# Stacking the heads of both row halves with one transfer per copy, in a cross-attention and mixture-of-experts kernel

### What does this kernel compute?

```python
# x: (8, 256, 256), ctx: (8, 256, 256), mask: (8, 256)
q, k, v = layernorm(x) @ Wq, ctx @ Wk, ctx @ Wv          # 16 heads of depth 16
scores = q_h @ k_h.T / 4 - (1 - mask) * 1e9 - (1 - tril) * 1e9
x = x + tanh(g_xattn) * concat(softmax(scores) @ v_h)
# experts: 8, hidden 512, the top 2 per token, weights by softmax over the two logits
z = layernorm(x)
x = x + tanh(g_ffn) * sum_e weight_e * ((silu(z @ W1[e]) * (z @ W2[e])) @ W3[e])
```

### Which lines change?

Before, each copy was written by two transfers of 128 KB, one for each parity: 64 rows of 2 KB are read and 16 neighbouring rows of the stack are written. Now one transfer of 256 KB per copy reads all 128 rows of a part and writes every fourth row of the stack, beginning at the number of the copy: 32 rows in all. The four copies of a head's rows are therefore interleaved in the stack, in q and k alike, so that the matmul sums the same products in another order. In a round 8 transfers take the place of 16. For the first batch, 6 of the 16 were issued by GpSimd; now SyncE issues all. The count of the semaphores and the waits of TensorE and of the first weight load follow.

```diff
-        STACK = 16 * 2 * 4
-        Q_POOL, K_POOL = 16 * 2, 16 * 4
+        STACK = 16 * 4
...
-        def stack(engine, parities, dst, parts, copies, part, done):
-            for parity in parities:
-                for r in copies:
-                    rows = slice(64 * parity + DEPTH * r, 64 * parity + DEPTH * (r + 1))
-                    engine.dma_start(dst[rows, :, :].bitcast(fp32).rearrange("p i s -> p (i s)"),
-                                     parts[part][64 * parity:64 * (parity + 1), :, :].bitcast(fp32)
-                                     .rearrange("p k s -> p (k s)")).then_inc(done, 16)
+        def stack(engine, dst, parts, copies, part, done):
+            for r in copies:
+                engine.dma_start(dst[r:P:4, :, :].bitcast(fp32).rearrange("p i s -> p (i s)"),
+                                 parts[part][:, :, :].bitcast(fp32).rearrange("p k s -> p (k s)")).then_inc(done, 16)
...
-                    parities = range(2) if now else range(1)
                     passed(k_upper, b + 2)
-                    stack(sp, parities, k_stack[1 - par], k_parts, (0, 2), 0, k_stacked)
+                    stack(sp, k_stack[1 - par], k_parts, (0, 2), 0, k_stacked)
                     passed(k_out, b + 2)
-                    stack(sp, parities, k_stack[1 - par], k_parts, (1, 3), 1, k_stacked)
+                    stack(sp, k_stack[1 - par], k_parts, (1, 3), 1, k_stacked)
...
                     passed(q_upper, b + 2)
-                    stack(sp, parities, q_stack[1 - par], q_parts, (0, 1), 0, q_stacked)
+                    stack(sp, q_stack[1 - par], q_parts, (0, 1), 0, q_stacked)
                     passed(q_out, b + 2)
-                    stack(sp, range(2), q_stack[1 - par], q_parts, (2, 3), 1, q_stacked)
+                    stack(sp, q_stack[1 - par], q_parts, (2, 3), 1, q_stacked)
...
-                        sp.wait_ge(q_stacked, STACK - Q_POOL)
+                        sp.wait_ge(q_stacked, STACK)
...
-                    if not now:
-                        pool.wait_ge(k_upper, 1)
-                        stack(pool, (1,), k_stack[0], k_parts, (0, 2), 0, k_stacked_pool)
-                        pool.wait_ge(k_out, 1)
-                        stack(pool, (1,), k_stack[0], k_parts, (1, 3), 1, k_stacked_pool)
-                        pool.wait_ge(q_upper, 1)
-                        stack(pool, (1,), q_stack[0], q_parts, (0, 1), 0, q_stacked_pool)
...
-                    pe.wait_ge(q_stacked, STACK * b + STACK - Q_POOL)
-                    pe.wait_ge(k_stacked, STACK * b + STACK - K_POOL)
-                    pe.wait_ge(q_stacked_pool, Q_POOL)
-                    pe.wait_ge(k_stacked_pool, K_POOL)
+                    pe.wait_ge(q_stacked, STACK * (b + 1))
+                    pe.wait_ge(k_stacked, STACK * (b + 1))
```

More of the change, by code:

```diff
@@ L218, in flamingo_moe @@
         q_stacked, k_stacked = sem("q_stacked"), sem("k_stacked")
-        q_stacked_pool, k_stacked_pool = sem("q_stacked_pool"), sem("k_stacked_pool")
         v_full, v_out = sem("v_full"), sem("v_out")
```

### Where does the old version spend its time?

One profiled execution on the slowest core, in us unless ns is written; L12 is line 12 of the kernel. 1 busy time (PEld: TensorE's weight loads), 2 busy tenths in 40 slices (PEclk: granted clock), 3 DMA queues, 4 the chain that ended last, 5 costly groups with the idle time before them and its releaser, 6 DMA issues.

```text
span 540.6 us, 9617 instructions
## 1 busy us (share of the span) xinstructions
PE 483.6 (89%) x2722; PEld 328.8 (61%) x2723; DVE 285.0 (53%) x934; ACT 233.5 (43%) x522; POOL 159.7 (30%) x159
## 2 busy tenths in 40 slices
PE   6669798989898989898769999999999999999981
PEld 5546576757575767665658465665666566566650
DVE  4058697969696978798592232233233223223330
ACT  2148587868677767786100222222222222222220
POOL 4320111102020201100165034434443443443422
PEclk9969899989898999999995999999999999999996
DMA  4979698988979696921100022322232232233321
GB/s 133 156 192 129 185 141 223 133 214 129 225 111 230 98 214 110 171 86 36 41 0 29 21 40 39 45 52 39 40 57 39 39 49 48 39 47 50 40 30 19
DMA packets 37415, 50.24 MB, mean 93 GB/s; under 512 B 4944, under 2 KB 24016, under 8 KB 37392
## 3 DMA queue, kind: packets, MB, share of 16 engines
q1 hardware_dynamic: 24752, 34.23, 33.3%
q0 software_dynamic: 7824, 11.15, 13.2%
q10 hardware_dynamic: 4816, 4.59, 2.9%
HBM read 23.73 MB, written 9.44 MB: 61 GB/s over the span
## 4 chain that ended last, share of the span: by engine, by line
PE 55%; DMA 13%; DVE 12%; SPq 7%; issue 6%; POOL 3%; ACT 1%; POOLq 0%; DVEq 0%; ACTq 0%
PE bank L1138 25%; PE bank L1154 12%; DMA q_stack<-q_parts 10%; SPq L292 6%; DVE probs L685 3%; PE bank L1001 3%; PE bank L1147 3%; PE bank L929 3%; PE bank L1015 2%; PE bank L988 2%; DMA out_rows<-y,scatter_row 2%; DVE probsT L693 2%; PE bank L1128 2%; POOL x_res L409 1%; PE bank L917 1%
## 5 line engine op out<-in xcount | busy, mean ns | idle before, releaser
L1138 PE MATMUL bank<-w_sb,rowsT 128*128 x312 | 147.3, 595 | 0.8 <-ACT rowsT L602 0.7
L524 ACT ACTIVATE probs<-probs,neg_max 128x256 f32<-128x256 f32 x256 | 113.5, 502 | 8.7 <-DVE neg_max L685 8.2
L685 DVE CUSTOM_DVE_ANT_0 probs<-bank,penalty 128x256 f32<-128x256 f32 x256 | 95.6, 418 | 36.9 <-PE bank L988 23.1
L880 DVE TENSOR_TENSOR hid<-bank,sig 128x512 f32<-128x512 f32 x39 | 27.0, 692 | 148.1 <-ACT sig L594 148.1
L462 POOL DMA_INDIRECT out_rows<-y,scatter_row x39 | 61.9, 1587 | 128.9 <-DVE y L887 119.9
L602 ACT ACTIVATE rowsT<-bank 128x256 f32<-128x256 f32 x39 | 15.0, 384 | 157.0 <-PE bank L1128 157.0
L1138 PEld LDWEIGHTS bank<-w_sb,rowsT 128*128 128x128 f32 x312 | 55.5, 190 | 43.3 <-issue 41.8
L1001 PE MATMUL bank<-ident,probs 128*128 128x128 f32 x512 | 81.0, 284 | 0.0
L1154 PE MATMUL bank<-w_sb,hidT 128*128 x312 | 73.7, 380 | 0.9 <-ACT hidT L598 0.9
L1001 PEld LDWEIGHTS bank<-ident,probs 128*128 128x128 f32 x512 | 60.9, 146 | 17.9 <-issue 10.7
L1154 PEld LDWEIGHTS bank<-w_sb,hidT 128*128 128x128 f32 x312 | 56.4, 190 | 7.7 <-issue 1.6
(11 more groups left out here) (135 smaller groups left out, 506.6 us busy)
## 6 DMA issues: line engine op xcount, KB each, us to landing
w_sb<-in_L_ffn_W SPq DMA_DIRECT2D x24, 512.0 KB, 7.5
q_stack<-q_parts SPq DMA_DIRECT2D x62, 128.0 KB, 5.0
k_stack<-k_parts SPq DMA_DIRECT2D x60, 128.0 KB, 5.2
out_rows<-x_res SPq DMA_DIRECT2D x8, 256.0 KB, 2.9
xn_rows<-xn_b SPq DMA_DIRECT2D x8, 256.0 KB, 5.4
c_in<-in_ctx ACTq DMA_DIRECT2D x7, 256.0 KB, 2.7
x_in<-in_x ACTq DMA_DIRECT2D x7, 256.0 KB, 7.7
mask_in<-in_mask_BxS_ik ACTq DMA_DIRECT2D x7, 128.0 KB, 8.0
```

The source lines that it names most:

```text
L524: ins = act.activation(probs[:, n % NSM, t, :], probs[:, n % NSM, t, :], ACT.Exp, bias=neg_max[:, n % NSM, t:t + 1], scale=-1.0)
L685: ins = dve.tensor_tensor_reduce(out=probs[:, n % NSM, t, :], in0=score_bank(b_par, n)[:, t * S:(t + 1) * S], in1=penalty[b_par][:, t, :], ...
L1138: ins = pe.matmul(dst[par][:, :], rowsT[:, par, k * P:(k + 1) * P], w[:, bass.ds(e * (KC * H) + k * H, H)], start=k == 0, stop=k == KC - 1)
```

### What were the times without the change?

| | us |
|---|---|
| median of 3 runs (543.37 to 549.0) | 546.85 |
| the profiled execution's own time | 542.34 |
| its span | 540.6 |
| PE busy | 483.6 |
| DVE busy | 285.0 |
| ACT busy | 233.5 |
| POOL busy | 159.7 |

### What did the forecast say?

TensorE's waits for the q stack, with full DMA engines, were taken as all the change could win: 13 us in seven later rounds plus 8 to 9 in the first batch, 22 of 546.85 us, giving 525 us, between 515 and 539.

### Faster or slower?

The edit saved 6.4% of the run time.

The changed kernel takes 511.45 us (median of 4 runs, 510.11 to 513.72), the kernel before, in runs beside it, 546.95 us. The ratio is 0.9362, with a 95% interval of 0.93 to 0.9423: 35.5 us less by the medians, where 22 were forecast and 515 was the lower bound. The profiled execution took 510.11 us, its span 508.3.

What follows compares the result with a forecast made beforehand.

Steps and rivals of the forecast that it cites:

- What bounds the kernel: Up to 257 us: TensorE waits 24.0 us over 8 round starts for the q stack; DMA engines full at 110 to 131 GB/s.
- The issue of half as many transfers: SyncE's q issues each round: four take about half of eight's 5.46 us, so the last leaves some 2.5 us earlier.
- The reason for the low rate: Stack writes: 32 rows spread over all 128 near the weights' 384 GB/s; 1 MB of q takes 3 to 5 us, not 8.
- The first batch: First round's wait for the q stack: 8 to 9 of 9.3 us won, as GpSimd's slow transfers go and the queue empties sooner.
- GpSimd's transfers: First batch: their removal named, with the queue emptying sooner, as reason for winning 8 to 9 us; no size of its own.
- The seven later rounds: TensorE's q stack waits of about 2.1 us at each later round's start: nearly all won, 7 times about 1.9, 13 us.
- the hold-up by VectorE: In place of the q stack waits, VectorE may hold a round up a little; no size given.
- The strongest way to the other side: SBUF-to-SBUF copies slow as such, or worse with every fourth row: rounds wait 1 us longer, 553 us; slower by over 1%: 0.04.

### Why the direction was right and the size too small

**The main cause.** The copies that stack the heads ran at a third of the DMA engines' rate because each wrote neighbouring rows of SBUF; written to every fourth row, the same bytes go at 393 GB/s in place of about 130. With transfers equal in number, size (128 KB), order and issuer, the kernel took 542.75 us with 16 neighbouring rows in each and 511.82 us with every fourth row. The changed kernel took 511.45 us against 546.95.

**What bounds the kernel: right.** I had named TensorE's wait for the q stack at each round's start, 24.0 us in all, and DMA engines that are full at 110 to 131 GB/s. In the changed kernel that wait is absent from TensorE's list.

**The issue of half as many transfers, said to free the last one 2.5 us earlier: right in the trace, worth little.** Four issues took 2.52 us, eight 5.46. But 256 KB transfers to 32 neighbouring rows, issued as quickly, left the kernel at 542.23 us against 544.71. Issue time was not what the wait hung on: the engines' queues were full, and an earlier issue only waits longer in them (7.0 us to landing, where the changed kernel has 2.5).

**The reason for the low rate, "one writes only 16 neighbouring rows; one that writes 32 rows spread over all 128 should come nearer to the rate of the weights": right in its effect, too coarse as a rule.** The measured rates at a DMA share near or little below 1 are 115 GB/s for 16 neighbouring rows, 127 for 32 neighbouring rows, 132 for 32 rows two apart over half the stack, 240 for 16 rows four apart over half of it (at a share of 0.92), and 393 for 32 rows four apart over all of it. At a step of one, twice the rows bring 115 to 127; the step of four alone doubles the rate, and only with it do the longer transfers over the whole stack add more.

The Trainium skill, page "SBUF — State Buffer", section "Door 1: The DMA port swizzle (why `[64,N]` ≈ `[32,N]`)", says that DMA bandwidth depends on how many of 16 ports the partitions reach, four neighbouring partitions lying on the same one. By its map 16 neighbours reach 4 ports, about 109 GB/s by an estimate from its 27.2 GB/s each, 32 neighbours, every second row of one half or every fourth row of one half 8 ports and 218 GB/s, and every fourth row of all 128 reaches all 16 and 436. The traces come near it for 16 neighbours (115), every fourth row of one half (240) and every fourth row of all (393). They differ for 32 neighbours and for every second row, where 127 and 132 were measured and not 218; the measurement decides. Why two apart is as bad as one apart, no run here shows: which engine writes which row at which moment isn't in the trace.

**The first batch, forecast at 8 to 9 us: nearly right.** From the first k issue to the first scores it took 9.3 us and not 19.2, 9.9 less. That GpSimd's transfers cost there was wrong as a main reason: with all from SyncE but to neighbouring rows the kernel kept a wait of 9.2 us there, and took 542.75 us against 544.71.

**The seven later rounds, forecast at 13 us: the step that failed.** From first to last scores the gain was 18.3 us. I had said that what the change can win lies in the waits alone, and had held the rest of the round to be unchanged. But only 9.5 of the 18.3 us are idle time of TensorE; the other 8.8 are products that run faster, 1584 of them in 187.7 us in place of 196.5. In the kernel before, the granted clock is at 1.2 GHz from 26 to 36 us, behind the first batch's long wait, and for some 3 us after five of the seven later waits (0.57 is the mean from 143 to 146 us), each time after TensorE had stood idle. From 115 to 118 us, at the low clock, a score product takes 578 ns on average and one with the identity 435; from 108 to 110 us, at 2.4 GHz, they take 330 and 280. In the changed kernel the low clock is left in one place of the rounds up to 208 us, from 27 to 31 us. That the idle time is the cause is shown by the kernel before with TensorE kept busy in the waits by products of no use, transfers as before: the mean clock in the stretch rose from 0.95 to 1.00, the useful products took 185.1 us and not 196.5, the stretch 210.8 us and not 216.7, and the kernel 531.34 us against 542.74.

The term for the waits was itself too high. The q stack's waits behind the first batch, 14.7 us, went, but a part came back as TensorE's wait for `xn_b`: 2.0 us before, 6.6 after, without the 1.3 us of the last batch, which before fell past 257 us. Forecast were 13 us, with the hold-up by VectorE named but put at nothing; what came was 9.5. That the waits gave less than forecast hid a part of the term that was missing. Two of the new wait's causes are in the chain of the changed kernel, the load of x at 92.32 and 118.44 us, 6.3 us each. The Trainium skill, page "TensorE: Matmul & The Clock Gate", section "HAM oscillation — how this bites in real kernels", tells of a kernel whose waits for DMA make the engine start each tile at the low clock; this trace agrees, with the clock down behind the waits of most rounds.

**What is left.** Of 32.3 us between the profiled spans, 2.4 lie ahead of the first stack, where both kernels do the same, and 1.7 behind the last scores. The first I put down to variation from one execution to the next, which no run here isolates. The second may be more: behind its last scores the kernel before took 292.8 us, the three kernels with rows one or two apart 292.0 to 292.5, the two with every fourth row 291.1 and 291.2, and the two in which TensorE was kept busy in the waits 290.1 and 290.2. The cause stays open. The kernel before itself gave medians of 542.74, 544.71 and 546.95 us in three sets of runs, so that 31 to 36 us is as closely as the gain is known. The range, whose lower bound was 515 us, had no room for the clock.

**The strongest way to the other side,** that a copy from SBUF to SBUF is slow as such, fell: at 393 GB/s these copies are as fast as the loads from HBM in the kernel before, 384 GB/s for the weights and, beside them, the next x.

### What carries over to other kernels?

Read GB/s beside the DMA share: engines that are full at a third of the rate that they reach elsewhere in the same trace may be held up by where the bytes go, as here, and a transfer that writes rows four apart, which costs nothing if the consumer can take any order within its contraction, may lift them threefold. Test this by changing the rows alone before merging transfers, since fewer or larger ones gain little when the queues are full. And a wait on TensorE's path should be priced with the low clock behind it: here 24.0 us of waits brought 11.4 us of slower products.

### What did the runs show of the hardware that had not been expected?

- The rate of these copies hangs on the step between the rows more than on their number: 32 rows in a block 127 GB/s, 32 rows two apart 132, 16 rows four apart 240 at a share of 0.92. At a step of four the larger transfer over twice the extent still adds: 393.
- The issue of a transfer by SyncE takes about 0.6 us for 128 KB and for 256 KB alike.
- TensorE can gain by doing products of no use: 5 of them in each wait of some 2 us and 20 in that of 9 us made the kernel 2% faster (531.34 us against 542.74; 5.9 us of it are seen between first and last scores), while twice as many made it 2% slower (554.55 against 544.71).
